# Folding the slice weights in the sort stage of a two-layer graph network kernel

## The chip, the cores and the metric

One core of a Trainium2 chip runs the whole program in one launch. The metric is the device time of one execution in microseconds (us); lower is better.

## The reference, cut to what matters

Two layers work on 3125 nodes of 256 features and 53125 edges sorted by destination. In the first layer a graph sum and a per-head mixing are added to x. Then comes the part that matters here, attention over "slices" of the nodes:

```
x_mid = (x @ W_x + b_x)                      # 256 -> 8 heads of 64
temp = clip(temperature, 0.1, 5.0)
slice_weights = softmax((x_mid @ W_slice + b_slice) / temp, axis=-1)
```

x here is the layer-normed sum. W_x, b_x, W_slice, b_slice and the temperature are inputs that don't depend on x, so per head the product W_x @ W_slice / temp (called wxs, 256 x 512 for all heads) and (b_x @ W_slice + b_slice) / temp (called bxs, one row of 512, kept on all partitions) can be worked out before any node is known. After the slices come a second layer with another pass over the edges, a mixing, and a mixture of experts.

## The kernel before, in words

The program is written engine by engine. Each stage is a function that opens a block with one instruction list for each engine; at the end of a block all engines meet. Inside it they are ordered by semaphores alone. Each engine runs its list in order. A helper `link` on VectorE (DVE) raises a semaphore after an instruction and waits for it ahead of the next.

**The stages** in order are `sort_and_first_norm` (0 to about 600 us), `first_edges` (to about 1260), `combine_first` (to 1308), `slice_weights` (1308 to 1437), `slice_attention`, `slices_back`, and then the second layer, its edges and the experts.

**The sort stage.** VectorE and TensorE (PE) work out for every edge its place in a list of tiles by destination bucket. The places of the first 48 columns of edges are ready first (`rows_of(slice(0, SL))`, L443), then 50 passes over the buckets (L448 to L451) give the rest (L456). GpSimd (POOL) then has one long loop (L351): 416 indirect DMAs, each of which scatters 128 edge records of 64 bytes to `rec_sorted` in DRAM. It waits for the zeroing of `rec_sorted` (`s_zero`) and for the first places, and once more at the 49th column for the rest. Meanwhile VectorE goes on with the first layer norm (from L458), stores z through SyncE (SP), runs a loop of five passes with products on TensorE (L469, L543), then adds z to x (L493) and builds `kv` (L496 to L510). The banks of PSUM in use are 0 to 3 for places and products, 5 for the counts, 6 for the first tile of each bucket (read last at L444) and 7 for the tile list (L539). SyncE issues all plain loads in one list (L291 to L317), then waits for z.

**The slices' stage.** Its head: SyncE loads `wxt` (64 x 8 x 257, that is W_x transposed by heads with b_x as a last column), `wslice` (64 x 64), `bslice` and `temp` (L1071 to L1074). TensorE waits for all four, folds with 24 products (L1170 to L1174, two instructions each), and VectorE scales the results into `wxs` and `bxs` (L1115 to L1124). TensorE waits for `s_ready` and only then begins its loop over 25 tiles of 125 nodes: `turn` transposes a tile (L1182) that ScalarE (ACT) has normalized (`load`, L1086); VectorE copies it to `ztr` (L1130); TensorE multiplies it by `wxs` (L1206); VectorE adds `bxs`, takes the maximum and subtracts it (L1149 to L1151); ScalarE takes the exponential (L1099); VectorE normalizes (L1135 to L1138); TensorE sums tokens and transposes the weights (L1190, L1196). ScalarE's list has `load(0)`, `load(1)`, then for tile t `load(t + 2)` ahead of the exponential of tile t.

Of the kernel before, what the change touches and what calls it, by code (L numbers as in the profile page):

```python
# [6 lines left out]
F32 = mybir.dt.float32  # L7
BF16 = mybir.dt.bfloat16
I32 = mybir.dt.int32
ALU = mybir.AluOpType  # L10
# [3 lines left out]
P = 128  # L14
N, D, E = 3125, 256, 53125
# [114 lines left out]
def bcast(ap, shape):  # L130
    return ap.to_broadcast(shape)
# [51 lines left out]
def rows(ap):  # L183

    return ap.rearrange("(t p) f -> p t f", p=NP_)


def row_to_all(ap, n, parts=P):

    return bass.AP(tensor=ap.tensor, offset=ap.offset, ap=[[0, parts], [1, n]])  # L190


def sort_and_first_norm(c):
# [3 lines left out]
    with ExitStack() as ctx:  # L197
        c.stage = ctx

        def sb(name, shape, dt=F32):  # L200
            return c.sb(name, shape, dt, ctx)
# [18 lines left out]
        last = sb("last", [NK, 1])  # L220
        off = sb("off", [KH2, ET])
        off_hl = sb("off_hl", [KH2, ET], BF16)
        hi_f = sb("hi_f", [KH2, ET])
        pick_row = sb("pick_row", [P, NK, P], BF16)
        iota_tile = sb("iota_tile", [NK, ST])
        SL, PER = 48, 10
# [1 line left out]
        sel = sb("sel", [KH2, NK, SL], BF16)  # L228
        part = sb("part", [P, NK // PER, SL])
        past = sb("past", [NK, ST])  # L230
        pos = sb("pos", [P, ET])
        posi = sb("posi", [P, ET], I32)
        lo = sb("lo", [P, ET], I32)
        hi = sb("hi", [P, ET], I32)
# [6 lines left out]
        hstd = sb("hstd", [NP_, 5 * H0])  # L241
        hr = sb("hr", [NP_, 5 * H0])
        zc = sb("zc", [NP_, 5, D])
        sq = sb("sq", [NP_, 5, D])
        zh = sb("zh", [NP_, 5, D])
        kw = sb("kw", [P, 2])
        kb = sb("kb", [P, 2])
        ks = sb("ks", [P, 2])
        vw = sb("vw", [P, D])
        vb = sb("vb", [P, D])  # L250
        kvt = sb("kvt", [P, 2, P])

        s_const = c.sem("s_const")
        s_x = c.sem("s_x")
# [28 lines left out]
        s_zh = c.sem("s_zh")  # L283
        s_zh_used = c.sem("s_zh_used")
        s_g = c.sem("s_g")
        s_kv = c.sem("s_kv")
        block = ctx.enter_context(nc.Block())

        @block.sync
        def _(sp):  # L290
            for dst, name in ((kw, "L0_mix_kln_weight"), (kb, "L0_mix_kln_bias")):  # L291
                with nc.allow_non_contiguous_dma("one column per chunk"):
                    for k in range(2):
                        sp.dma_start(dst[:, k:k + 1], a[name][k * P:k * P + P].unsqueeze(1)).then_inc(s_kv, 16)
            sp.dma_start(vw[:, :], row_to_all(a["L0_mix_vln_weight"], D)).then_inc(s_kv, 16)
            sp.dma_start(vb[:, :], row_to_all(a["L0_mix_vln_bias"], D)).then_inc(s_kv, 16)
            sp.wait_ge(s_const, 1)
            sp.dma_start(src_i[:, 0:ET - 1], a["src_cols"]).then_inc(s_src, 16)
            sp.dma_start(src_i[0:EREST, ET - 1:ET], a["src_rest"]).then_inc(s_src, 16)
            sp.dma_start(dst_i[:, 0:ET - 1], a["dst_cols"]).then_inc(s_dst, 16)  # L300
            sp.dma_start(dst_i[0:EREST, ET - 1:ET], a["dst_rest"]).then_inc(s_dst, 16)
            sp.dma_start(rec_in[:, 0:ET - 1, :], a["rec_cols"]).then_inc(s_rec, 16)
            sp.dma_start(rec_in[0:EREST, ET - 1, :], a["rec_rest"]).then_inc(s_rec, 16)
            zr = c.rec_dram.rearrange("(p s r) f -> p s (r f)", p=P, s=4)
            for s in range(4):
                sp.dma_start(zr[:, s, :], zeros[:, :]).then_inc(s_zero, 16)
            sp.dma_start(c.x[:, :, :], rows(a["x"])).then_inc(s_x, 16)
            for h in range(2):
                for to, of in enumerate((0, 2, 3, 1)):
                    sp.dma_start(c.ew3[h * MUL:h * MUL + MUL, to * MUL:(to + 1) * MUL],  # L310
                                 a["L1_gnn_fc_w3"][:, of * MUL:(of + 1) * MUL]).then_inc(s_ew, 16)
            sp.wait_ge(s_ewz, 2)
            for q in range(2):
                sp.dma_start(c.ew2[q * MUL:q * MUL + MUL, q * MUL:q * MUL + MUL], a["L1_gnn_fc_w2"]).then_inc(s_ew, 16)
            for j in range(UN):
                lo = j % 2 * MUL
                sp.dma_start(c.ew1[j * NB:j * NB + NB, j % GM // 2, lo:lo + MUL], a["L1_gnn_fc_w1"]).then_inc(s_ew, 16)  # L317
            sp.wait_ge(s_z, 1)
            sp.dma_start(rows(c.z_dram), c.z[:, :, :]).then_inc(s_zd, 16)
            sp.wait_ge(s_zd, 16)  # L320
            for h in range(2):
                sp.wait_ge(s_scat[h], 16 * ET // 2)
# [50 lines left out]
        def _(dve):  # L373
# [81 lines left out]

            rows_of(slice(SL, ET))  # L456

            dve.wait_ge(s_x, 16)  # L458
            layer_norm_stats(c, dve, link, stats, varp)
            link(v.tensor_scalar(varp[:, :], c.mv[:, :, 1], EPS, None, ALU.add))  # L460
# [52 lines left out]
        def _(pe):  # L513
# [25 lines left out]
            mm(bank[7][0:1, 0:ST], c.ones[0:NK, 0:1], past[:, :], start=True, stop=True).then_inc(s_bkt, 1)  # L539

            pe.wait_ge(s_rank_used, NK + 1)

            def products(i, first, last):  # L543
                pe.wait_ge(s_zh, i * 2 + 2)
# [477 lines left out]
def slice_weights(c, swt, tokens):  # L1022
# [5 lines left out]
    with ExitStack() as ctx:  # L1028
        c.stage = ctx

        def sb(name, shape, dt=F32):
            return c.sb(name, shape, dt, ctx)

        wxt = sb("wxt", [G, H0, D + 1])
        wslice = sb("wslice", [G, G])
        bslice = sb("bslice", [P, G])
        temp = sb("temp", [P, H0])
        rtemp = sb("rtemp", [P, H0])
        wxs = sb("wxs", [P, 2, HG])
        bxs = sb("bxs", [P, HG])  # L1040
        zr = sb("zr", [NP_, 4, D])
        zall = sb("zall", [NP_, NT, D + 1])
        ztr = sb("ztr", [P, 2, 2 * NP_])
# [3 lines left out]
        mx = sb("mx", [NP_, 2, H0])  # L1047
        tot = sb("sw_tot", [NP_, 2, H0])
        inv = sb("sw_inv", [NP_, 2, H0])
        s_w = c.sem("sl_s_w")  # L1050
        s_ones = c.sem("sl_s_ones")
        s_fold = c.sem("sl_s_fold")
        s_ready = c.sem("sl_s_ready")
        s_in = c.sem("sl_s_in")
        s_tp = c.sem("sl_s_tp")
        s_ztr = c.sem("sl_s_ztr")
# [8 lines left out]

        def heads(ap):
            return ap.rearrange("p (h g) -> p h g", h=H0)

        @block.sync
        def _(sp):  # L1070
            sp.dma_start(wxt[:, :, :], a["L0_ffn_wxt"].rearrange("(h d) f -> d h f", h=H0)).then_inc(s_w, 16)  # L1071
            sp.dma_start(wslice[:, :], a["L0_ffn_W_slice"]).then_inc(s_w, 16)
            sp.dma_start(bslice[:, :], row_to_all(a["L0_ffn_b_slice"], G)).then_inc(s_w, 16)
            sp.dma_start(temp[:, :], row_to_all(a["L0_ffn_temperature"], H0)).then_inc(s_w, 16)  # L1074
            sp.wait_ge(s_w, 64)

        @block.gpsimd
        def _(pool):
# [33 lines left out]
        def _(dve):  # L1112
            v = nc.vector
            link = Chain(dve, s_dve)
            dve.wait_ge(s_w, 64)  # L1115
            link(v.tensor_scalar(temp[:, :], temp[:, :], 5.0, 0.1, ALU.min, ALU.max))
            link(v.reciprocal(rtemp[:, :], temp[:, :]))
            dve.wait_ge(s_fold, 1)
            rt = bcast(rtemp[:, :].unsqueeze(2), [P, H0, G])
            for k in range(2):  # L1120
                v.tensor_tensor(heads(wxs[:, k, :]), heads(bank[k][:, :]), rt, ALU.mult)
            link(v.tensor_tensor(heads(bxs[:, :]), heads(bank[2][:, :]),
                                 bcast(bslice[:, :].unsqueeze(1), [P, H0, G]), ALU.add))
            v.tensor_tensor(heads(bxs[:, :]), heads(bxs[:, :]), rt, ALU.mult).then_inc(s_ready, 1)  # L1124
            dve.wait_ge(s_ready, 1)

            def turn(t, u):
                dve.wait_ge(s_tp, t + 1)
# [37 lines left out]
        @block.tensor  # L1166
        def _(pe):
            mm = nc.tensor.matmul
            pe.wait_ge(s_w, 64)
            for h in range(H0):  # L1170
                own = slice(h * G, h * G + G)
                for k in range(2):
                    mm(bank[k][:, own], wxt[:, h, k * P:k * P + P], wslice[:, :], start=True, stop=True)
                r = mm(bank[2][:, own], bcast(wxt[:, h, D:D + 1], [G, P]), wslice[:, :], start=True, stop=True)  # L1174
            r.then_inc(s_fold, 1)
            pe.wait_ge(s_ready, 1)

            def turn(t, u):
                pe.wait_ge(s_in, t + 1)
# [1576 lines left out]
def build(nc, args, out):  # L2756
    with ExitStack() as ctx:
        c = Core(nc, ctx, args, out)
        c.deg = c.sb("deg", [NP_, NT])
        with ExitStack() as graph:  # L2760
            c.ew1 = c.sb("ew1", [P, 2, P], F32, graph)
            c.ew2 = c.sb("ew2", [P, P], F32, graph)
            c.ew3 = c.sb("ew3", [P, 4 * MUL], F32, graph)
            sort_and_first_norm(c)
            c.rec = c.sb("rec", [P, ST, RF], F32, graph)
            acc = c.sb("acc0", [P, NK + 1, P + 1], F32, graph)
            first_edges(c, acc)
            combine_first(c, acc)
        with ExitStack() as slices:
            swt = c.sb("swt", [P, 4, N], F32, slices)  # L2770
            tokens = c.sb("tokens", [P, 4, D + 1], F32, slices)
            pw = c.sb("pw", [P, 4, D], F32, slices)
            slice_weights(c, swt, tokens)
            slice_attention(c, tokens, pw)
            slices_back(c, swt, pw)
        c.clear_stages()
        mix(c)
        with ExitStack() as graph:
            c.rec = c.sb("rec2", [P, ST, RF], F32, graph)
            acc = c.sb("acc1", [P, NK + 1, 4 * MUL], F32, graph)  # L2780
            second_edges(c, acc)
            second_nodes(c, acc)
        with ExitStack() as ffn:
            plan = Plan(c, ffn)
            route(c, plan)
            experts(c, plan)
# [43 lines left out]
```

## Time and profile before

| what | us |
|---|---|
| median of 3 runs | 3061.3 |
| lowest and highest run | 3055.66, 3072.02 |
| the profiled execution, its own time | 3065.09 |
| its span | 3063.4 |
| mean granted TensorE clock in it | 0.819 |

The profile is of one execution. For each engine it gives start and duration of every instruction, the idle time before it and what ended that idle time. The granted clock is a share of TensorE's full speed: 1.00 is 2.4 GHz and 0.50 is 1.2 GHz. Busy shares are means over stages with different limits, so one stage has to be read at a time.

### The profile page before, as it was taken

Reading aid. Unit: us, or ns where it says so; the run is one execution under the profiler, and the core shown is the slowest. Engines: PE = TensorE matmul, PEld = TensorE weight load, DVE = VectorE, ACT = ScalarE, POOL = GpSimd, SP = SyncE. Lnnn points to the kernel's source line nnn. Section 1 sums busy time; section 2 is a strip of 40 time slices with the busy share of each in tenths; the row PEclk is TensorE's granted clock in tenths of the full one; section 3 lists DMA queues with packets and bytes.
Section 4 is the critical chain, followed back from the end, with each engine's and each line's share of the span. In section 5 each row is a group of like instructions: output and inputs, shape, how many; then the busy total and the mean of one; then the engine's idle time right before and its main releaser. Section 6 shows DMA issues by size and latency. Waiting matters only on the chain. (4 is left out here: it accounts for less than half of the span.)

```text
span 3063.4 us, 55793 instructions
## 1 busy us (share of the span) xinstructions
PE 1980.1 (65%) x15426; PEld 1428.3 (47%) x15426; DVE 1771.4 (58%) x3515; ACT 977.5 (32%) x3085; POOL 1574.9 (51%) x1527
## 2 busy tenths in 40 slices
PE   5350000087888888788778759985666666548997
PEld 2240000044444444655634338875666666536664
DVE  7630000055555545567569968869999998674332
ACT  1000000044444444233233310005666666312332
POOL 3877777677766767000000046627777776003554
PEclk8555555589888878789889979998999999759999
DMA  4100000066655656300011169958777777052333
GB/s 151 47 5 7 6 7 6 28 210 204 197 193 191 192 188 182 66 8 19 2 40 34 36 147 255 235 133 275 230 230 234 227 230 196 3 174 70 57 55 47
DMA packets 175335, 368.94 MB, mean 120 GB/s; under 512 B 41736, under 2 KB 104443, under 8 KB 172920
## 3 DMA queue, kind: packets, MB, share of 16 engines
q1 hardware_dynamic: 104456, 212.58, 22.4%
q0 software_dynamic: 70768, 155.01, 19.9%
q8 instruction: 54, 0.88, 0.1%
q14 instruction: 57, 0.47, 0.0%
HBM read 259.29 MB, written 108.16 MB: 120 GB/s over the span
## 5 line engine op out<-in xcount | busy, mean ns | idle before, releaser
L622 POOL DMA_INDIRECT g<-z_rows,dst_all x464 | 441.8, 952 | 184.1 <-issue 133.0
L355 POOL DMA_INDIRECT rec_sorted<-rec_in,row x416 | 425.4, 1023 | 169.9 <-issue 130.7
L2078 POOL DMA_INDIRECT e_g<-y_rows,dst_all x348 | 405.2, 1164 | 164.0 <-issue 97.2
L2090 ACT ACTIVATE e_ohs<-e_oh,rec 128x64 f32<-128x64 f32 x1392 | 345.0, 334 | 201.0 <-DVE e_oh L2105 196.2
L2167 PE MATMUL bank<-e_prod,e_oh 128*64 128x128 f32 x928 | 190.8, 289 | 194.0 <-DVE e_prod L2123 194.0
L805 DVE TENSOR_TENSOR acc<-acc,bank 128x129 f32 x464 | 134.5, 290 | 297.6 <-PE bank L868 206.7
L868 PE MATMUL bank<-g,oh 128*64 128x129 f32 x1856 | 225.3, 327 | 118.9 <-DVE acc L805 97.0
L644 POOL DMA_INDIRECT far<-y_rows,dst_all x116 | 136.0, 1173 | 298.7 <-DVE mx_qt L1808 252.4
L829 PE MATMUL bank<-ident,e_attr 128*128 128x128 f32 x29 | 10.4, 358 | 410.2 <-ACT e_attr L719 410.2
L778 DVE MEMSET acc<- 128x6579 f32 x1 | 5.5, 5541 | 402.4 <-issue 402.4
L868 PEld LDWEIGHTS bank<-g,oh 128*64 128x64 f32 x1856 | 111.4, 151 | 265.7 <-issue 143.1
L745 ACT ACTIVATE g<-g,rec 128x256 f32<-128x256 f32 x464 | 208.5, 506 | 51.1 <-DMA g<-z_rows,dst_all 50.6
L2123 DVE TENSOR_TENSOR e_prod<-e_w,e_g 128x768 f32<-128x768 f32 x232 | 220.7, 951 | 0.0
L2132 DVE TENSOR_TENSOR acc<-acc,bank 128x256 f32 x464 | 193.2, 416 | 32.6 <-PE bank L2173 14.5
L2168 PE MATMUL bank<-e_prod,e_oh 128*64 128x128 f32 x928 | 208.4, 308 | 0.0
L829 PEld LDWEIGHTS bank<-ident,e_attr 128*128 128x128 f32 x29 | 4.3, 148 | 421.5 <-issue 421.5
L2007 PE MATMUL bank<-mx_work,mx_bd 128*128 128x250 f32 (+1 forms) x832 | 179.4, 374 | 27.5 <-DVE mx_work L1852 27.5
L2167 PEld LDWEIGHTS bank<-e_prod,e_oh 128*64 128x64 f32 x928 | 94.5, 143 | 208.5 <-ACT e_ohs L2090 122.5
L856 PE MATMUL bank<-ew,e_h 64*128 64x256 f32 x928 | 188.7, 488 | 0.0
L2169 PE MATMUL bank<-e_prod,e_ohs 128*64 128x128 f32 x928 | 185.9, 284 | 0.0
L2007 PEld LDWEIGHTS bank<-mx_work,mx_bd 128*128 128x128 f32 x832 | 156.3, 194 | 47.4 <-DVE mx_work L1852 29.3
L797 DVE TENSOR_TENSOR e_wout<-bank,rec 128x512 f32<-128x512 f32 x232 | 159.5, 687 | 3.1
(439 smaller groups left out, 5073.9 us busy)
## 6 DMA issues: line engine op xcount, KB each, us to landing
w_rows<-e_wout SPq DMA_DIRECT2D x116, 512.0 KB, 3.2
e_w<-w_rows SPq DMA_DIRECT2D x116, 512.0 KB, 4.0
mx_shf<-q_rows SPq DMA_DIRECT2D x192, 125.0 KB, 6.5
e_g<-g_rows SPq DMA_DIRECT2D x29, 512.0 KB
g_rows<-far POOLq DMA_DIRECT2D x14, 1024.0 KB, 8.8
ex_w<-in_L_ffn_W SPq DMA_DIRECT2D x16, 512.0 KB, 10.2
g<-z_rows,dst_all POOLq DMA_INDIRECT x464, 3.4
rec_sorted<-rec_in,row POOLq DMA_INDIRECT x416, 2.1
```

Of the source, the lines that this page charges most:

```text
L355: nc.gpsimd.indirect_dma_start(out=c.rec_dram, out_offset=bass.IndirectOffsetOnAxis(ap=row[0:n, t:t + 1], axis=0), in_=rec_in[0:n, t, :], ...
L622: nc.gpsimd.indirect_dma_start(out=slots[j % UN], out_offset=None, in_=table, in_offset=bass.IndirectOffsetOnAxis(ap=c.dst_all[:, j:j + 1] ...
L745: nc.scalar.activation(g[:, u, 0:D], g[:, u, 0:D], ACT.Copy, scale=flat(rec, j)[:, R_W:R_W + 1]).then_inc(s_weighed, 1)
L856: r = mm(bank[(2 if k % 2 == 0 else 6) + h][:, pair * 4 * MUL:(pair + 1) * 4 * MUL], h2[half, k // 2 % 2, col:col + P], w3[half, :], start ...
L868: r = mm(bank[u % 2][at, 0:P + 1], oh[:, u % (2 * OG), :], g[:, u, side * P:(side + 1) * P + 1], start=True, stop=True)
L2007: mm(bank[i % 2][:, 0:w], bd[:, half, s, :], work[:, i % 2, s * QC:s * QC + w], start=s == 0, stop=False)
L2078: nc.gpsimd.indirect_dma_start(out=g[:, u, :], out_offset=None, in_=c.y_dram, in_offset=bass.IndirectOffsetOnAxis(ap=c.dst_all[:, j:j + 1] ...
L2090: r = nc.scalar.activation(ohs[:, u % 8, d, :], oh[:, u, :], ACT.Copy, scale=flat(rec, j)[:, R_SH + 1 + d:R_SH + 2 + d])
L2123: return v.tensor_tensor(prod[:, u % 8:u % 8 + OG, 1 + 3 * kind:4 + 3 * kind, :], bcast(w[:, u:u + OG, 1 + kind:2 + kind, :], [P, OG, 3, M ...
L2132: v.tensor_tensor(flat(acc, b), flat(acc, b), bank[u % 8][:, 0:4 * MUL], ALU.add).then_inc(s_acc, 1)
L2167: mm(low[:, 0:4:2, :], one, of[:, 0:2, :], start=True, stop=False)
L2168: mm(high[:, 0:4:2, :], one, of[:, 2:4, :], start=True, stop=False)
```

## The change

Loads, products and scaling of the fold move from the head of `slice_weights` into `sort_and_first_norm`. `wxs` and `bxs` become tensors that live from the start to the end of the slices' stages. Three buffers of the sort stage share memory to make room: `hi_f` lies in `scan[0]`, `pos` in `t0`, and `wxt` in the memory of `sq` and `zh`. The four loads stand on SyncE behind the load of x and ahead of those of `ew3`. The products stand on TensorE behind L539 and L541 (the last of the places), into banks 4, 5 and 6. The scaling stands on VectorE behind the second `rows_of` (L456) and ahead of the wait for x (L458). In the slices' stage the semaphores `s_w`, `s_fold` and `s_ready` and their waits go, and SyncE has no list there any more.

```diff
@@ sort_and_first_norm @@
-        hi_f = sb("hi_f", [KH2, ET])
+        hi_f = scan[0]
-        pos = sb("pos", [P, ET])
+        pos = t0
-        sq = sb("sq", [NP_, 5, D])
-        zh = sb("zh", [NP_, 5, D])
+        sq_zh = sb("sq_zh", [NP_, 10 * D])
+        sq = sq_zh[:, 0:5 * D].rearrange("p (t f) -> p t f", t=5)
+        zh = sq_zh[:, 5 * D:10 * D].rearrange("p (t f) -> p t f", t=5)
+        wxt = sq_zh[0:G, 0:H0 * (D + 1)].rearrange("p (h f) -> p h f", h=H0)
...
             sp.dma_start(c.x[:, :, :], rows(a["x"])).then_inc(s_x, 16)
+            sp.dma_start(wxt[:, :, :], a["L0_ffn_wxt"].rearrange("(h d) f -> d h f", h=H0)).then_inc(s_sl, 16)
+            sp.dma_start(wslice[:, :], a["L0_ffn_W_slice"]).then_inc(s_sl, 16)
+            sp.dma_start(bslice[:, :], row_to_all(a["L0_ffn_b_slice"], G)).then_inc(s_sl, 16)
+            sp.dma_start(temp[:, :], row_to_all(a["L0_ffn_temperature"], H0)).then_inc(s_sl, 16)
...
             rows_of(slice(SL, ET))
+            dve.wait_ge(s_sl, 64)
+            link(v.tensor_scalar(temp[:, :], temp[:, :], 5.0, 0.1, ALU.min, ALU.max))
+            link(v.reciprocal(rtemp[:, :], temp[:, :]))
+            dve.wait_ge(s_fold, 1)
+            rt = bcast(rtemp[:, :].unsqueeze(2), [P, H0, G])
+            for k in range(2):
+                v.tensor_tensor(heads(wxs[:, k, :]), heads(bank[4 + k][:, :]), rt, ALU.mult)
+            link(v.tensor_tensor(heads(bxs[:, :]), heads(bank[6][:, :]),
+                                 bcast(bslice[:, :].unsqueeze(1), [P, H0, G]), ALU.add))
+            v.tensor_tensor(heads(bxs[:, :]), heads(bxs[:, :]), rt, ALU.mult)
             dve.wait_ge(s_x, 16)
...
             pe.wait_ge(s_rank_used, NK + 1)
+            pe.wait_ge(s_sl, 64)
+            pe.wait_ge(s_past, 1)
+            for h in range(H0):
+                own = slice(h * G, h * G + G)
+                for k in range(2):
+                    mm(bank[4 + k][:, own], wxt[:, h, k * P:k * P + P], wslice[:, :], start=True, stop=True)
+                r = mm(bank[6][:, own], bcast(wxt[:, h, D:D + 1], [G, P]), wslice[:, :], start=True, stop=True)
+            r.then_inc(s_fold, 1)
@@ slice_weights: the same lines go, with @@
-            sp.wait_ge(s_w, 64)
-            dve.wait_ge(s_w, 64)
-            v.tensor_tensor(heads(bxs[:, :]), heads(bxs[:, :]), rt, ALU.mult).then_inc(s_ready, 1)
-            dve.wait_ge(s_ready, 1)
-            pe.wait_ge(s_w, 64)
-            pe.wait_ge(s_ready, 1)
```

## Rows read from the trace of the kernel before

**Rows 1.** The profile's page: span, then busy us, share and instructions of each engine.
```profile
span 3063.4 us, 55793 instructions
PE 1980.1 (65%) x15426; PEld 1428.3 (47%) x15426; DVE 1771.4 (58%) x3515; ACT 977.5 (32%) x3085; POOL 1574.9 (51%) x1527
```
**Rows 2.** Instructions of L355, with duration min/median/max in ns, and the idle time before them.
```profile
L355 POOL DMA_INDIRECT rec_sorted<-rec_in,row x416: 867/958/6963, 44.4 to 599.6; - x139
  issue: 130.7, 415
```
**Rows 3.** Timeline of the sort stage: start, duration, engine, line, operation.
```profile
44.36 1.12 POOL L355 DMA_INDIRECT rec_sorted<-rec_in,row  x1 [39.24 <-DVE row L430]
...
78.60 0.54 DVE L430 SCALAR_TENSOR_TENSOR row<-lo,hi 128x368 int32<-128x368 int32 x1
...
205.49 0.87 DVE L510 TENSOR_SCALAR kv<-kvt 32x32 f32<-32x32 f32 x4
...
599.58 0.87 POOL L355 DMA_INDIRECT rec_sorted<-rec_in,row  x1 [0.30 <-issue]
607.32 0.12 POOL L712 MEMSET g<- 128x16 f32 x1 [6.87 <-POOLq L197]
```
**Rows 4.** Timeline of the slices' head: start, duration, engine, line, operation, idle before it.
```profile
1308.94 0.69 SPq L1071 DMA_DIRECT2D wxt<-in_L_ffn_wxt  x1
...
1309.63 0.58 ACT L1086 ACTIVATE zr<-x,shift,rstd 125x256 f32<-125x256 f32 x1
...
1310.61 0.58 ACT L1086 ACTIVATE zr<-x,shift,rstd 125x256 f32<-125x256 f32 x1
...
1315.02 1.11 PE L1173 MATMUL bank<-wslice,wxt 64*128 64x64 f32 x4 [9.79 <-DMA temp<-in_L_ffn_temperature]
...
1325.63 1.29 DVE L1121 TENSOR_TENSOR wxs<-bank,rtemp 128x512 f32<-128x512 f32 x2 [10.22 <-PE bank L1174]
1326.83 0.68 DVE L1122 TENSOR_TENSOR bxs<-bank,bslice 128x512 f32<-128x512 f32 x1
1327.55 0.69 DVE L1124 TENSOR_TENSOR bxs<-bxs,rtemp 128x512 f32<-128x512 f32 x1
...
1328.29 1.09 PE L1182 MATMUL bank<-ident,zr 125*128 125x125 f32 x4 [2.78 <-DVE bxs L1124]
1329.08 0.76 DVE L1130 COPY ztr<-bank 128x250 f32<-128x250 f32 x2 [0.84 <-PE bank L1182]
...
1329.55 3.04 PE L1206 MATMUL bank<-wxs,ztr 128*125 128x512 f32 x4 [0.16 <-DVE ztr L1130]
...
1336.74 1.88 PE L1206 MATMUL bank<-wxs,ztr 128*125 128x512 f32 x4
```
**Rows 5.** Windows: busy us of each engine, granted clock (PEclk), DMA share, GB/s.
```profile
1321.00:1325.00 4.00, 4.00 (x21) 4.00 (x21) 0.00 (x0) 0.00 (x0) 0.00 (x0) 0.50 0.01 4
...
1331.00:1332.00 1.00, 1.00 (x2) 0.33 (x1) 0.00 (x0) 0.00 (x0) 0.00 (x0) 0.64 0.00 0
1332.00:1334.00 2.00, 2.00 (x8) 0.92 (x6) 1.33 (x2) 0.00 (x0) 0.00 (x0) 1.00 0.00 0
...
1461.00:1462.00 1.00, 1.00 (x6) 0.56 (x6) 0.00 (x0) 0.00 (x0) 0.00 (x0) 0.78 0.00 0
```
**Rows 6.** Timeline of SyncE's queue in the sort stage: its first load after x.
```profile
9.09 38.38 SPq L310 DMA_DIRECT2D ew<-in_L_gnn_fc_w  x1
```
**Rows 7.** Timeline of the sort stage: scatters of GpSimd beside long VectorE instructions.
```profile
69.85 6.95 DVE L451 TENSOR_TENSOR pos<-pos,bank 128x368 f32<-128x368 f32 x11
...
71.08 0.96 POOL L355 DMA_INDIRECT rec_sorted<-rec_in,row  x1 [0.31 <-issue]
...
104.88 6.83 DVE L464 TENSOR_TENSOR z<-x,mv 125x6400 f32<-125x6400 f32 x1
105.58 6.96 POOL L355 DMA_INDIRECT rec_sorted<-rec_in,row  x1 [0.31 <-issue]
```
**Rows 8.** Windows, GpSimd alone: length, busy us and count, clock, DMA share, GB/s.
```profile
79.00:210.00 131.00, 105.93 (x83) 0.50 0.10 30
210.00:600.50 390.50, 293.00 (x307) 0.50 0.04 7
```

More of the change, by code:

```diff
@@ L251, in sort_and_first_norm @@
         kvt = sb("kvt", [P, 2, P])
+        wslice = sb("wslice", [G, G])
+        bslice = sb("bslice", [P, G])
+        temp = sb("temp", [P, H0])
+        rtemp = sb("rtemp", [P, H0])
+        wxs, bxs = c.wxs, c.bxs
         s_const = c.sem("s_const")
@@ L285, in sort_and_first_norm @@
         s_g = c.sem("s_g")
+        s_sl = c.sem("s_sl")
+        s_fold = c.sem("s_fold")
         s_kv = c.sem("s_kv")
@@ L456, in _, with heads @@
             rows_of(slice(SL, ET))
+            def heads(ap):
+                return ap.rearrange("p (h g) -> p h g", h=H0)
+            dve.wait_ge(s_sl, 64)
[8 more added lines that the diff above has]
+            v.tensor_tensor(heads(bxs[:, :]), heads(bxs[:, :]), rt, ALU.mult)
             dve.wait_ge(s_x, 16)
@@ L1032, in sb @@
             return c.sb(name, shape, dt, ctx)
[L1034 to L1040, printed above, removed]
+        wxs, bxs = c.wxs, c.bxs
         zr = sb("zr", [NP_, 4, D])
@@ L1049, in slice_weights @@
         inv = sb("sw_inv", [NP_, 2, H0])
-        s_w = c.sem("sl_s_w")
         s_ones = c.sem("sl_s_ones")
-        s_fold = c.sem("sl_s_fold")
-        s_ready = c.sem("sl_s_ready")
         s_in = c.sem("sl_s_in")
@@ L1067, in heads @@
             return ap.rearrange("p (h g) -> p h g", h=H0)
[L1069 to L1074, printed above, removed]
-            sp.wait_ge(s_w, 64)
         @block.gpsimd
@@ L1114, in _ @@
             link = Chain(dve, s_dve)
-            dve.wait_ge(s_w, 64)
[L1116 to L1123, printed above, removed]
-            v.tensor_tensor(heads(bxs[:, :]), heads(bxs[:, :]), rt, ALU.mult).then_inc(s_ready, 1)
-            dve.wait_ge(s_ready, 1)
             def turn(t, u):
@@ L1168, in _ @@
             mm = nc.tensor.matmul
-            pe.wait_ge(s_w, 64)
[L1170 to L1175, printed above, removed]
-            pe.wait_ge(s_ready, 1)
             def turn(t, u):
@@ L2759, in build @@
         c.deg = c.sb("deg", [NP_, NT])
+        fold = ExitStack()
+        c.wxs = c.sb("wxs", [P, 2, H0 * G], F32, fold)
+        c.bxs = c.sb("bxs", [P, H0 * G], F32, fold)
         with ExitStack() as graph:
@@ L2775, in build @@
             slices_back(c, swt, pw)
+        fold.close()
         c.clear_stages()
```

## The prediction

> **What bounds the kernel now.** I read the page first, then the two stretches that the change touches. The page [rows 1] names no single bound: TensorE is busy for 65% of the span, VectorE 58%, GpSimd 51%, so the bound changes by stage, and each stage ends for all engines together. A microsecond therefore counts where it lies on the chain of its own stage, and nowhere else.
>
> In the sort stage I read the instructions of the scatter line and the timeline. GpSimd's 416 scatters run from 44.4 us to 600.5 us with a median of 0.958 us, and before 415 of them it idles for "issue" only, 130.7 us in all [rows 2]: it waits for nobody between its first scatter and its last. The next stage begins at 607.3 us [rows 3]. VectorE has its last work of the stage done at 205.49 + 0.87 = 206.4 us [rows 3]. So GpSimd alone sets the end, and whatever VectorE and TensorE do there has 600.5 − 206.4 = 394 us of cover.
>
> In the slices' stage I read the timeline of the head. All engines are free at about 1308.9 us. ScalarE has the first tile ready at 1309.63 + 0.58 = 1310.2 us and the second at 1310.61 + 0.58 = 1311.2 us. TensorE does not take them: it waits 9.8 us for the last of the loads, folds from 1315.02 to about 1325.6, waits 2.78 us for VectorE's scaling, and transposes the first tile at 1328.29 us; its first product with wxs starts at 1329.55 us [rows 4]. Behind that TensorE is nearly always busy to the end of the stage. The reader is to see that loads, fold and scaling stand one behind the other on the chain of this stage, while the tile itself had been waiting for 18 us.
>
> **The change part by part.**
>
> (1) What goes at the slices' head. After the change the first transposes can start at 1310.2 us. The second turn stands ahead of the first product in TensorE's list and needs the second tile, ready at 1311.2 us. Both turns together took 1.09 us at half clock, 0.55 us each [rows 4], so the second one is issued by about 1311.75 us. VectorE's copy of the first tile (0.38 us, half of 0.76 [rows 4]) is done by then: 1310.2 + 0.55 + 0.1 + 0.38 = 1311.2. The first product with wxs starts at about 1311.75 us in place of 1329.55: **−17.8 us**. What is late next is ScalarE's second tile, no longer a load. Bounds: 18.1 us if nothing but the first tile held it (1328.29 − 1310.2), 17.0 us if an engine needs some more tenths to begin.
>
> (2) TensorE's clock at the head. The granted clock was 0.50 (1.2 GHz) all through the fold, 4.00 us busy in the 4 us from 1321, and rose to 1.00 (2.4 GHz) only between 1331 and 1332, some 3.4 us after the transposes of 1328.29 [rows 4, 5]. So the fold did not lift the clock for the loop, and taking it away takes no warmth away. If the clock again rises 3.4 us after the first transposes, it does so at 1313.7 to 1315, which is what a plain shift by 17.8 gives (1331.7 − 17.8 = 1313.9): 0 us. Bounds: earlier by so much that the first products (3.04 us at half clock, 1.88 at full [rows 4]) run fast, −1.2 us; at a later restart, of the products from 1456, it rose only in the window from 1461 [rows 5], some 5.5 us after the start: 2.1 us more of half clock, in which half the work is lost, +1.0 us. I take 0, since the same instructions made the rise before.
>
> The Trainium skill, "TensorE: Matmul & The Clock Gate" (What's actually happening), says that the throttled clock is the default and that sustained activity of the array releases it. Read simply, that rule speaks against the change, as it takes 10 us of activity away ahead of the loop. Here the row decides against that reading, since the clock stood at 0.50 for the whole fold. By the rule the loss would be that of the rival on the clock below; by the row it is nothing.
>
> (3) The four loads on SyncE in the sort stage. They stand ahead of 26 small loads (L310 to L317), and the first load behind x held SyncE for 38.38 us, from 9.09 to 47.5 us [rows 6]. All that the start of the scatters waits for is issued ahead of it. The four issues lie at 0.69 us at most each [rows 4], so SyncE's later ones come up to 2.8 us later; the first that needs them is VectorE at L489, behind its five passes, and its whole chain has 394 us of cover. Cost 0; without that cover 2.8 us. The data is needed at about 77 us. At the slices' head the last of it had landed 6.1 us after the first issue (1315.0 − 1308.9 [rows 4]), so even issued behind the 47.5 us it is there by 54 us.
>
> (4) The fold on TensorE in the sort stage. It stands behind the last places. It lasted 10.2 to 10.6 us at half clock [rows 4] and would last half of that at full clock; nobody but VectorE waits for it.
>
> (5) The wait and the scaling on VectorE. Behind it are queued the first layer norm, z, the store of z, the five passes, L493 and kv. The second part of the places, the only thing that GpSimd still waits for, stands ahead of the wait: it is written at 78.60 + 0.54 = 79.1 us, and GpSimd asks for it at its 49th scatter, 44.36 + 48 x 1.26 = 105 us (0.96 and 0.30 idle for each [rows 2, 3]). VectorE's delay is 5 to 10.6 us for the fold plus 2.8 us for the scaling (1.29 + 0.68 + 0.69 and small ones [rows 4]), 8 to 14 us. It lies in the 394 us. Cost 0; without the cover up to 14 us.
>
> (6) GpSimd beside VectorE. This is the one way in which VectorE's new work reaches the bound of the stage. A scatter beside L464, which reads two tensors of SBUF, took 6.96 us in place of 0.96, while one beside L451, which reads one from PSUM, kept its 0.96 us [rows 7]. Of the four scaling instructions three read PSUM like L451, and one (L1124, 0.69 us [rows 4]) reads SBUF twice like L464. It can hold one scatter for 0 to 0.69 us; the two small ones on temp add up to 0.4 us at most. I take +0.4 us. Besides, VectorE's long instructions move by some 8 to 14 us against the scatters' rhythm of 1.26 us. They cost GpSimd 105.93 − 83 x 0.954 = 26.7 us now, with 0.954 = 293.00/307 [rows 8]; none is added, but where in a scatter each begins changes: −1 to +1 us, taken as 0.
>
> The Trainium skill, "SBUF — State Buffer" (Who interferes with whom), has the rule for this: a VectorE instruction with two SBUF inputs contends with a GpSimd instruction that reads SBUF, one with at most one such input does not. The trace agrees, with 6.96 against 0.96 us. If all four scaling instructions did contend, the cost would be up to 2.8 us in place of 0.4.
>
> (7) Shared buffers. hi_f, pos and wxt have their earlier readers behind them in program order on the same engines or by (5)'s wait. 0 us.
>
> **The sum.** −17.8 + 0 + 0.4 = −17.4 us. Against the profiled execution: 3065.1 − 17.4 = 3047.7 us. That execution is 3.8 us above the median of the three runs, 3061.3, and 2.1 us above their mean, 3063.0; from the median I would get 3043.9. I predict 3045.6, from the mean, as three runs that lie from 3055.7 to 3072.0 don't fix their middle better.
>
> **The rivals.**
>
> *Part of the gain is given back at the head* (chance 0.2). With the fold gone, TensorE and VectorE meet their loops right behind the barrier, and something that ran beside the fold, such as the fetching of the loops' instructions, could show. For it: the fold's 13 us of waits hid whatever came there. Against it: ScalarE, which has no fold in its list, has its second instruction out by 1309.6. The nearest price is that of a load from DRAM, up to 6.1 us [rows 4] on one or both of the engines one behind the other: a gain of 8 to 14 us, 3049 to 3055 us.
>
> *The clock stays low in the loop* (chance 0.04, the one that ends slower). The place is the loop of the slices; the mechanism is that the fold's activity was a condition of the rise at 1331.7 after all. Each microsecond of half clock on a busy TensorE loses half, so the gain of 17.4 us is eaten when the rise comes 35 us later than in the case above; the loop lasts about 108 us, so the worst is 54 − 17 = +37 us, 3098 us, and from 65 us of low clock on it is slower by over 0.5% (17.4 + 15.3 = 32.7, twice). Against it: in part (2) the clock rose in a few microseconds from products of this same kind, with 10 us of fold before it that had not lifted it.
>
> *The change does not do what it says* (chance 0.03): the next thing at the head is late anyway, for instance if the barrier of the stage rather than the loads holds TensorE. TensorE's idle time ended by the load and by VectorE's scaling [rows 4] speaks against it. 3061 us.
>
> *More than the sum* (chance 0.06): the clock rises before the first product and the scatters fall better, −17.8 − 1.2 − 1 = −20 us, 3043 us.
>
> **How the numbers follow.** The forecast itself has 0.67. About 0.5%, 15.3 us, is what a measurement of this kernel can tell from no change. The forecast's 17.4 us lies only just above that line, and medians of runs that scatter over 16 us can hide the 2 us between: of its 0.67 I give 0.52 to faster and 0.15 to same. Of the first rival 0.03 goes to faster and 0.17 to same; the third goes to same, the fourth to faster, the clock to slower. Faster 0.61, same 0.35, slower 0.04. The range: down to a median of 3057 less 20, 3037; up to the far end of the first rival, 3055.6. That leaves out the clock, most of the third rival and the tails.
>
> **What would show it.** In the changed kernel's profile: TensorE's first transposes of the slices at 1.3 us behind the stage's start, with ScalarE's zr as the releaser; first product some 17.8 us earlier relative to the stage's start; clock at 1.00 about 3.4 us behind the transposes; last scatter ending at 600.5 within 1.5 us; VectorE's end of the sort stage at 214 to 220 us in place of 206.4; fold at about 77 us, ended well ahead of 90. It is wrong if the first scatter starts later than 44.4, if the last one ends more than 2 us later, or if the length of the slices' stage shrinks by less than 15 us.

## The result and the profile after

The changed kernel takes 3019.26 us (median of 4 runs, 3011.12 to 3033.35) against 3058.48 us before (4 runs). The ratio is 0.9874, 95% interval 0.9849 to 0.9899: **39 us faster**, where 17 were forecast, and the time lies below the forecast range of 3037 to 3055.6 us. Run again later it gave 3026.42 us (7 runs) against 3054.7 us (28 runs), ratio 0.9898 [0.9868, 0.9927], 28 us faster. So the gain is 28 to 39 us, and the forecast misses 11 to 22 us of it.

The page after, its span and busy times, answers to [rows 1]:

```profile
span 3013.4 us, 55774 instructions
PE 1936.1 (64%) x15426; PEld 1403.8 (47%) x15426; DVE 1773.3 (59%) x3515; ACT 976.1 (32%) x3085; POOL 1573.0 (52%) x1527
```

VectorE, ScalarE and GpSimd do the same work to 2 us; TensorE is busy for 44 us less on the same 15426 instructions. In the profiled executions 50 us are gone. To see where, take the first instruction of each stage in the two timelines. The kernel before (TensorE's first transposes of the combining stage, SyncE's first load of the slice attention; the others stand in [rows 3, 4]):

```profile
1255.26 0.66 PE L991 MATMUL bank<-ident,acc 128*128 128x128 f32 x2 [2.81 <-PEq L657]
...
1437.64 0.38 SPq L1260 DMA_DIRECT2D wfx<-in_L_ffn_W_fx  x1
```

The changed kernel:

```profile
598.02 0.87 POOL L368 DMA_INDIRECT rec_sorted<-rec_in,row  x1 [0.30 <-issue]
605.76 0.12 POOL L747 MEMSET g<- 128x16 f32 x1 [6.87 <-POOLq L197]
...
1232.47 0.66 PE L1026 MATMUL bank<-ident,acc 128*128 128x128 f32 x2 [2.89 <-PEq L692]
...
1284.66 0.14 POOL L1097 MEMSET zall<- 125x25 f32 x1 [51.23 <-POOLq L947]
...
1395.78 0.39 SPq L1259 DMA_DIRECT2D wfx<-in_L_ffn_W_fx  x1
```

| stretch | before | after | difference |
|---|---|---|---|
| sort stage, to the memset of g | 607.3 | 605.8 | −1.5 |
| first edge stage | 647.9 | 626.7 | **−21.2** |
| combining stage | 53.7 | 52.2 | −1.5 |
| slices' stage, to the attention's first load | 128.7 | 111.1 | **−17.6** |
| the rest | 1625.8 | 1617.6 | −8.2 |

The slices' stage gives what was forecast. The edge stage, in which the change touches nothing, gives more than that. The 8.2 us of the rest are chance: in a second profile of the unchanged kernel (before_again, below) that stretch lasted 1615.0 us.

The slices' head after, from the timeline; it answers to [rows 4]:

```profile
1284.84 0.60 ACT L1104 ACTIVATE zall<-x,shift,rstd 125x256 f32<-125x256 f32 x1 [1.25 <-POOL zall L1097]
1285.34 0.58 ACT L1104 ACTIVATE zr<-x,shift,rstd 125x256 f32<-125x256 f32 x1
...
1285.98 0.68 PE L1181 MATMUL bank<-ident,zr 125*128 125x125 f32 x2 [5.04 <-ACT zr L1104]
...
1286.96 0.68 PE L1181 MATMUL bank<-ident,zr 125*128 125x125 f32 x2 [0.31 <-ACT zr L1104]
...
1287.44 3.29 PE L1205 MATMUL bank<-wxs,ztr 128*125 128x512 f32 x4
```

ScalarE's zr now releases TensorE. The first product with wxs starts 2.8 us behind the stage's first instruction, against 1329.55 − 1308.94 = 20.6 before: 17.8 us less.

The fold in the sort stage: what VectorE does behind the places, the scatters beside it, and VectorE's last instruction of the stage:

```profile
78.92 0.54 DVE L443 SCALAR_TENSOR_TENSOR row<-lo,hi 128x368 int32<-128x368 int32 x1
...
86.29 1.29 DVE L480 TENSOR_TENSOR wxs<-bank,rtemp 128x512 f32<-128x512 f32 x2 [6.51 <-PE bank L575]
87.50 0.68 DVE L481 TENSOR_TENSOR bxs<-bank,bslice 128x512 f32<-128x512 f32 x1
88.21 0.69 DVE L483 TENSOR_TENSOR bxs<-bxs,rtemp 128x512 f32<-128x512 f32 x1
...
215.32 0.73 DVE L537 TENSOR_SCALAR kv<-kvt 32x32 f32<-32x32 f32 x4
```

```profile
44.10 1.12 POOL L368 DMA_INDIRECT rec_sorted<-rec_in,row  x1 [38.99 <-DVE row L443]
...
86.08 0.96 POOL L368 DMA_INDIRECT rec_sorted<-rec_in,row  x1 [0.30 <-issue]
87.34 0.96 POOL L368 DMA_INDIRECT rec_sorted<-rec_in,row  x1 [0.31 <-issue]
88.60 1.13 POOL L368 DMA_INDIRECT rec_sorted<-rec_in,row  x1 [0.30 <-issue]
```

All of it lies under the scatters, which end at 598.9 us.

### The profile page after: what moved, and what is told of

Read it like the earlier page. It is cut to its first block and busy times, and to the rows that moved or that the text cites. A ratio compares the mean times of both kernels' runs of the same rounds, so it can differ in the third digit from the quotient of the medians.

```text
span 3013.4 us, 55774 instructions
## 1 busy us (share of the span) xinstructions
PE 1936.1 (64%) x15426; PEld 1403.8 (47%) x15426; DVE 1773.3 (59%) x3515; ACT 976.1 (32%) x3085; POOL 1573.0 (52%) x1527
## 5 line engine op out<-in xcount | busy, mean ns | idle before, releaser
L903 PE MATMUL bank<-g,oh 128*64 128x129 f32 x1856 | 213.0, 307 | 135.0 <-DVE acc L840 105.4
L891 PE MATMUL bank<-ew,e_h 64*128 64x256 f32 x928 | 174.2, 455 | 0.0
```

Source lines behind the costliest of these rows:

```text
L903: r = mm(bank[u % 2][at, 0:P + 1], oh[:, u % (2 * OG), :], g[:, u, side * P:(side + 1) * P + 1], start=True, stop=True)
```

## The experiments

The edge loop runs 29 rounds of 16 tiles. In each tile TensorE sums messages into a bank, and VectorE adds the bank to `acc`, at a bucket whose number it first reads into a register. Three things could make this stage shorter. **A**: chance, in where TensorE's clock falls and rises. **B**: the tensors of that stage lie 6 KB per partition elsewhere. **C**: the sort stage's added instructions push all later ones of their engine to other places in its list. Two controls and two halves of the change were run first.

**The kernel before, again.** No edit.

> The kernel before, unchanged, for a second profile. From the first scatter's stage end (GpSimd's memset of g) to the first transposes of the combining stage the first edge stage lasted 647.9 us before and 626.6 us in the changed kernel, though the change touches nothing in it. Theory A (chance: where TensorE's clock falls and rises differs from execution to execution): this second profile can show the edge stage anywhere from 627 to 648 us, as likely below 638 as above. Theories B (the moved memory) and C (the moved instructions): it is again 640 to 650 us, and the time is within 0.3% of the kernel before.

Measured: 3055.93 us (10 runs), ratio 1.0004 [0.9981, 1.0027]; edge stage 650.5 us, just outside the 640 to 650 that B and C expected.

**The memory part alone.** Before, with

```diff
-        hi_f = sb("hi_f", [KH2, ET])
-        pos = sb("pos", [P, ET])
+        hi_f = scan[0]
+        pos = t0
...
+        c.wxs = c.sb("wxs", [P, 2, H0 * G], F32, fold)
+        c.bxs = c.sb("bxs", [P, H0 * G], F32, fold)
```

> The kernel before with only the memory part of the change: wxs and bxs allocated at the start, so that every later tensor of the sort and edge stages lies 6 KB per partition elsewhere, and hi_f, pos, sq and zh sharing memory; fold and loads stay at the slices' head. Theory B (placement in memory speeds the edge stage): edge stage 622 to 632 us, total 20 to 25 us under before. Theories A and C: edge stage as before, total within 6 us of before.

Measured: 3056.45 us (10 runs), ratio 1.0011 [0.9991, 1.0030]; edge stage 655.4 us, 24 to 33 us away from what B expected. B falls.

**Both folds.** The changed kernel, with the old head put back ahead of the slices' loop:

```diff
+            sp.dma_start(wxt[:, :, :], a["L0_ffn_wxt"].rearrange("(h d) f -> d h f", h=H0)).then_inc(s_w, 16)
...
+            pe.wait_ge(s_w, 64)
+            for h in range(H0):
...
+            dve.wait_ge(s_ready, 1)
```

> The changed kernel, but the slices' stage loads, folds and scales once more at its head as before, so the sort stage and the memory are those of the changed kernel and the gain at the head is given back (17.6 us by the two profiles). Theory C (the instructions added to the sort stage speed the edge stage by moving the later code) and theory B: edge stage 622 to 632 us, total 20 to 25 us under before. Theory A: total within 6 us of before on the median, edge stage scattered. If it is C and not B, memory_only stays at before and this one doesn't.

Measured: 3044.91 us (10 runs), ratio 0.9972 [0.9945, 0.9999], 10 us under before, with a spread of 3028.78 to 3064.42. Its slices' stage is that of the kernel before (129.2 us), its edge stage 645.6 us. So the sort stage's half of the change has a gain of its own, of less than the 20 us of the first two profiles. Both forecasts were missed: C's 622 to 632 us and 20 to 25 us of gain, and A's total within 6 us of before.

**The changed kernel, again.** No edit.

> The changed kernel, unchanged, for a second profile. Slices' stage 111 us, 17.6 less than before, by every theory. Theory A: edge stage anywhere from 627 to 648 us. B and C: 620 to 633 us, total 36 to 42 us under before.

Measured: 3026.42 us (7 runs), against 3054.7; slices' stage 111.4 us; edge stage 646.0 us and not 626.7. C's 620 to 633 us and its 36 to 42 us of total gain were missed, and the edge stage lies where A put it. So chance (A) has a part too: windows of the edge stage of the changed kernel, first and second profile, with the granted clock 0.93 and 0.84:

```profile
613.00:1229.00 616.00, 477.92 (x3497) 259.26 (x3497) 327.15 (x812) 276.24 (x750) 440.04 (x464) 0.93 0.64 199
```

```profile
613.00:1229.00 616.00, 514.99 (x3429) 279.54 (x3429) 321.99 (x789) 271.28 (x743) 434.93 (x458) 0.84 0.61 195
```

What tells the two groups of kernels apart is an idle time of VectorE. In the edge loop it makes a set of one-hots (oh, which mark the local node of each edge) ahead of every fourth addition to acc, so four times a round. Behind three of the four the addition starts after 0.53 us, or when TensorE is ready. Behind the first one of a round, right after the loop has jumped back, it mostly waits for "issue" (in 21 to 26 of some 26 rounds of the kernel before). The kernel before (second profile), then the changed one:

```profile
879.18 0.43 DVE L784 TENSOR_TENSOR oh<-iota,rec 128x256 f32<-128x256 f32 x1 [0.31 <-issue]
880.78 0.29 DVE L805 TENSOR_TENSOR acc<-acc,bank 128x129 f32 x1 [1.17 <-issue]
```

```profile
747.64 0.43 DVE L819 TENSOR_TENSOR oh<-iota,rec 128x256 f32<-128x256 f32 x1 [0.31 <-issue]
748.94 0.29 DVE L840 TENSOR_TENSOR acc<-acc,bank 128x129 f32 x1 [0.87 <-issue]
```

Its mean over some 27 rounds, taken from the timeline between 645 and 1225 us, is 1.28 to 1.32 us in before, before_again and memory_only, and 0.82 to 0.95 us in both_folds, after and after_again. The view of waits, from 640 to 1225 us, shows VectorE's "issue" idle and how long TensorE waits for the additions. The first is 13 to 26 us less in all three profiles with the longer list; the second is not always, and was 105.4 us from 645 us on in the changed kernel's first profile. Before, again:

```profile
PE bank L868 <- DVE acc L805: 101.9, 154, 1.4
DVE acc L805 <- issue: 76.3, 143, 1.5
```

The changed kernel, second profile:

```profile
PE bank L903 <- DVE acc L840: 78.7, 130, 1.0
DVE acc L840 <- issue: 60.2, 142, 1.4
```

The trace also times VectorE's register instructions, which these views leave out, and they say what the idle time is made of. Ahead of each addition VectorE reads the bucket's number into a register (`value_load`, L802). That read takes 0.30 us at most places of a round. The first of a round takes 1.00 to 1.05 us on average in the profiles of before, before_again and memory_only, and 0.56 to 0.63 us in those of both_folds, after and after_again. Loading instructions from DRAM in every round is not the reason: in the 480 us from 690, some 21 rounds, the queue that brings instructions moved three packets, in the kernel before and in the changed one alike.

```profile
q14 instruction: 3, 0.02, 0.0%
```

TensorE waits for these additions. The next three kernels split the head from the sort stage, and VectorE's list from TensorE's.

**The slices' half alone.** Before, without loads, fold and scaling. The kernel leaves the fold out: GpSimd fills wxs and bxs with zeros.

```diff
+            nc.gpsimd.memset(wxs[:, :, :], 0.0).then_inc(s_ready, 1)
+            nc.gpsimd.memset(bxs[:, :], 0.0).then_inc(s_ready, 1)
...
-            dve.wait_ge(s_ready, 1)
+            dve.wait_ge(s_ready, 2)
...
-            for h in range(H0):
```

> The kernel before with only the slices' half of the change: no loads, no fold, no scaling at the head, and none in the sort stage. It leaves the fold out: wxs and bxs are zeros set by GpSimd, so the slice weights are uniform. Theory D (the forecast's own mechanism, the head is worth 17.8 us and nothing else is systematic but what the sort stage adds): slices' stage 111 to 113 us against 129, edge stage as before at 645 to 656 us, total 15 to 19 us under before, that is about 3038 against 3055. Theory C (the instructions added to the sort stage are worth some 10 us more in the edge stage) expects the same here, since the sort stage is untouched; it falls if this kernel is 25 us or more under before.

Measured: 3036.7 us (7 runs) against 3055.47, ratio 0.9932 [0.9913, 0.9951], 18.8 us under. Slices' stage 111.6 us, edge stage 649.6 us, idle time 1.31 us. The forecast's own mechanism is worth what the forecast said, and it leaves the edge stage alone.

**Seven empty instructions on VectorE in the sort stage.** Before, with

```diff
             rows_of(slice(SL, ET))
+            for _ in range(7):
+                dve.nop().then_inc(s_pad, 1)
```

> The kernel before with seven empty instructions on VectorE in the sort stage, at the place where the change puts its seven, and nothing else. Theory C1 (the extra 10 us come from where VectorE's later instructions lie, seen as an idle time of about 1.3 us by 'issue' ahead of every 13th of 16 additions in the edge loop): that idle time goes or shrinks from 19 to 25 occurrences to under 8, TensorE's longest waits for VectorE fall from 1.4 to 1.0 us, total 5 to 15 us under before, with a spread of over 20 us as in both_folds. Theory C2 (it is TensorE's added list) and theory A (chance): the 1.3 us idle times stay at 19 or more, total within 5 us of before.

Measured: 3041.4 us (10 runs), ratio 0.9945 [0.9930, 0.9960], **14 us under before for seven instructions that do nothing**. Idle time 1.00 us, edge stage 636.8 us. The idle time shrank but stayed as frequent, TensorE's longest wait fell from 1.4 to 1.2 us and not to 1.0, and the spread was 15.6 us, not over 20: C1 had the time right and these details wrong.

**96 empty instructions on TensorE.** Before, with `for _ in range(96): pe.nop().then_inc(s_pad, 1)` where the change has its fold.

> The kernel before with 96 empty instructions on TensorE in the sort stage, as many as the fold's 48 weight loads and 48 products, and nothing on VectorE. Theory C1: VectorE's 1.3 us idle times stay at 19 or more in the edge loop, total within 5 us of before. Theory C2: total 5 to 15 us under before.

Measured: 3052.09 us (10 runs), ratio 0.9993 [0.9976, 1.0010]; idle time 1.30 us, edge stage 652.7 us. The length of TensorE's list does not do it.

**The same seven at the end of VectorE's list.** Behind `kv`, where VectorE then idles for nearly 400 us, so that no other instruction of the sort stage moves in time:

```diff
                     v.tensor_scalar(c.kv[own, k, own], kvt[own, k, own], 1.0 / N, None, ALU.mult)
+            for _ in range(7):
+                dve.nop().then_inc(s_pad, 1)
```

> The kernel before with seven empty instructions on VectorE at the very end of its list in the sort stage, where it is idle for 390 us, so no other instruction of that stage moves. Theory C1 (the place of the edge loop's instructions alone): as pad_dve7, idle ahead of the addition about 1.0 us, total 10 to 16 us under before. Rival C3 (something in the sort stage that the seven shift in time): idle 1.28 to 1.32 us, total within 5 us of before.

Measured: 3041.38 us (9 runs), ratio 0.9947 [0.9925, 0.9969], 15 us under; idle time 1.06 us, edge stage 635.5 us. So no shift in time inside the sort stage is needed: that seven more instructions stand in VectorE's list ahead of the edge loop is enough.

**Two, and 64.** As the first pad, with other counts.

> The kernel before with two empty instructions on VectorE in the sort stage. Theory C1, with a fall in steps by instruction: idle between 1.1 and 1.3 us, total 0 to 8 us under before. If any shift at all does it: idle under 1.05 us and total 10 to 16 us under before.

> The kernel before with 64 empty instructions on VectorE in the sort stage. Theory C1 with a period that divides 64: idle 1.28 to 1.32 us, total at before. Without such a period, as the four padded forms of the changed kernel suggest (0.75 to 1.02 us): idle 0.75 to 1.05 us, total 8 to 20 us under before.

Measured: with two, 3055.8 us, ratio 0.9990 [0.9971, 1.0009], idle 1.31 us, edge stage 658.1 us, nothing gained. With 64, 3034.89 us, ratio 0.9936 [0.9916, 0.9956], 22 us under where at most 20 were expected, idle 1.02 us, edge stage 629.0 us. Here the addition waited for TensorE in 15 of 27 rounds and for "issue" in 12.

**More of them in the changed kernel.** 8, 16, 32 and 57 on top of the change's own seven, in search of a better kernel and of a period.

> The changed kernel with 8 more empty instructions on VectorE in the sort stage. Idle by 'issue' ahead of the addition behind one of the four one-hots of a round in the edge loop: 1.28 to 1.32 us in the five kernels with VectorE's list as before, 1.00 with seven more, 0.82 to 0.95 in the three with the change's. Theory C1 (only the place of VectorE's instructions sets it): 8 more change this idle time again, by 0.1 us or more, or move it to another of the four, and the time goes with it, by some 10 us for each 0.4 us. If it falls to 0.53, the common value, the total is 3005 to 3020. Rival C3 (the seven real instructions help by something else, such as the later start of the layer norm): idle stays at 0.82 to 0.95, total 3015 to 3030.

> The same with 16 more. Theory C1: the idle time differs again from the changed kernel's 0.82 to 0.95, total from 3005 to 3040 by it. Rival C3: idle 0.82 to 0.95, total 3015 to 3030.

> The same with 32 more. Theory C1: as with 16; if the places repeat after 32, idle and total are the changed kernel's. Rival C3: idle 0.82 to 0.95, total 3015 to 3030.

> The same with 57 more, so that VectorE's list is 64 longer than in the kernel before. Theory C1, if the places repeat after 64: idle back at 1.28 to 1.32 us and total at before less the head alone, 3034 to 3040. C1 without such a period, and C3: another value, or 0.82 to 0.95 and 3015 to 3030.

| added | us (runs) | ratio to before | idle us | edge stage us |
|---|---|---|---|---|
| 8 | 3019.45 (4) | 0.9891 [0.9845, 0.9937] | 0.75 | 634.3 |
| 16 | 3024.98 (6) | 0.9923 [0.9894, 0.9951] | 1.02 | 629.6 |
| 32 | 3016.73 (4) | 0.9899 [0.9869, 0.9929] | 0.86 | 623.6 |
| 57 | 3023.55 (8) | 0.9911 [0.9884, 0.9937] | 0.94 | 635.9 |

None differs from the changed kernel (0.9898, 0.9874) by more than the intervals. All four totals lie in the 3015 to 3030 us that C3, the rival that gives the gain to the seven real instructions, expected; the idle time left its 0.82 to 0.95 us with 8 and with 16. These four alone would not have told C1 from C3; seven empty instructions in the kernel before did. A return to 1.3 us after 64 more than before did not come, so no period of 64 is there, and the 10 us for each 0.4 us of idle that the expectation gave is not seen within this group. None is a better kernel that could be told from the change.

## Why the prediction was right and wrong

**(1) The head, −17.8 us: right.** The first product came 17.8 us earlier in its stage (20.6 to 2.8), and the stage shrank by 17.6. ScalarE's second tile is what is late next, as said; head_only gives 18.8 us for this step alone in the timed runs.

**(2) The clock at the head, 0 us: right within its bounds.** It rose between 1290 and 1291, some 4.3 us behind the first transposes and not 3.4, and 3.3 us in place of 3.04 were spent in the first products. Windows after:

```profile
1286.00:1291.00 5.00, 4.69 (x11) 2.37 (x12) 1.08 (x3) 3.18 (x5) 0.00 (x0) 0.57 0.00 0
1291.00:1294.00 3.00, 1.66 (x4) 0.37 (x2) 2.90 (x6) 1.07 (x3) 0.00 (x0) 1.00 0.00 0
```

The rival on the clock falls: the fold was no condition of the rise.

**(3), (4), (5) The work in the sort stage under GpSimd's cover: right.** SyncE's issue of wxt took 38.35 us, as L310's first load did before, and the data was there when TensorE asked. The fold ran from 77.0 to 86.2 us, 9.2 us, between the two bounds. The layer norm began at 88.82 in place of 79.06, and VectorE ended its stage at 216.1 in place of 206.4, inside the forecast 214 to 220.

**(6) GpSimd beside VectorE, +0.4 us: right in kind, 0 to 0.2 in size.** L483 reads SBUF twice, and the one scatter that began while it ran took 1.13 us in place of 0.96; the two beside the instructions that read PSUM kept 0.96. In the changed kernel's second profile a scatter began 0.01 us ahead of L483 and also kept its 0.96 us. The rule of the Trainium skill, "SBUF — State Buffer" (Who interferes with whom), on two SBUF inputs agrees with the first profile; in the second the same pair of instructions showed no delay. The stage ended 1.5 us earlier in one profile; over all profiles it ended between 604.5 and 610.3 us with and without the change, so neither sign is shown.

**The step that failed is in the sum**, which had only the terms of the two stages that the diff touches, and in (5), which said "Cost 0" of VectorE's added instructions because they have cover where they stand. That is true of their time. It is not true of their number: seven more instructions in VectorE's list ahead of the edge loop shorten an idle time in every round of that loop, and that loop has no cover. TensorE waits for these additions, and GpSimd in turn for TensorE's release of its buffers: from 645 to 1225 us that last wait comes to 44 to 56 us in the first group below and to 16 to 46 us in the second. In the six profiles of kernels whose list has none or two more (before, before_again, memory_only, head_only, pad_pe96, pad_dve2) the edge stage lasts 648 to 658 us, the idle time is 1.28 to 1.32 us, and the first read of a bucket's number in a round takes 1.00 to 1.05 us. In the ten profiles with seven or more it lasts 624 to 646 us, the idle time is 0.75 to 1.06 us and that read 0.50 to 0.76 us. The groups do not meet. The timed runs put the term at 10 us (both_folds), 14 (pad_dve7), 15 (pad_end7) and 22 (pad_dve64). With the head's 18 that makes 28 to 40 us, and 28 and 39 were measured.

The rival "more than the sum" had the sign and neither place nor size; its cause, a clock that rises before the first product, did not happen.

**How much of it is the clock.** The granted clock of the edge stage is 0.83 to 0.86 in the six and 0.83 to 0.93 in the ten, so it has to be held equal. Two profiles of each group stood at 0.83. The stage lasted 655.4 and 658.1 us in memory_only and pad_dve2, and 645.6 and 646.0 us in both_folds and after_again: 9 to 13 us less without any help of the clock, as a saving of 0.3 to 0.5 us in each of 29 rounds would give (9 to 15 us). TensorE was busy for the same time in both. The stage without its ends, memory_only and both_folds:

```profile
616.00:1260.00 644.00, 526.89 (x3494) 285.48 (x3492) 323.96 (x811) 276.14 (x749) 442.38 (x464) 0.83 0.62 189
612.00:1247.00 635.00, 528.54 (x3496) 285.11 (x3494) 326.80 (x813) 276.25 (x749) 440.54 (x464) 0.83 0.62 193
```

The means of the groups (652 and 634 us) lie 18 us apart, and the rest of that goes with a clock that is higher in most of the ten.

**What stays open.** That the count of VectorE's earlier instructions sets the idle time is shown, and that most of it is the first read behind the loop's jump. Why that read is slower or faster by the place of the loop in the list is not shown. Nor is it shown whether the higher clock follows from the shorter idle time or is chance. Chance there is within one kernel: the two profiles of the changed kernel, at 0.93 and 0.84, differ by 19 us in the edge stage, and its seven later timed runs took 3009 to 3017 us at a mean clock of 0.830 to 0.837 and 3026 to 3039 us at 0.815 to 0.818. Of the first result's 39 us the clock may hold the 11 by which the second is smaller; this is not shown.

## What to carry to other kernels

Work that depends on no data of the pass belongs under the longest stretch that another engine bounds, and the gain at its old place can be read off the timeline to a microsecond. But a loop whose engine waits for "issue" in every round can be sensitive to how many instructions stand ahead of it, as this one was, so an edit of one stage can move the time of another: compare all stages, and repeat the profile of each kernel before a difference of 20 us is explained, with profiles of equal clock side by side. When such an effect is suspected, a few empty instructions where the engine idles anyway test it.

## What was not expected of the hardware

Seven empty instructions on VectorE, 400 us or more ahead of the loop, made the kernel 14 to 15 us faster; two did nothing; 96 on TensorE did nothing.

TensorE's clock fell while the fold ran without a gap. Windows of the changed kernel's sort stage:

```profile
77.00:78.00 1.00, 1.00 (x10) 0.98 (x9) 0.80 (x2) 0.00 (x0) 0.86 (x1) 1.00 0.07 8
78.00:79.00 1.00, 1.00 (x10) 1.00 (x8) 0.93 (x4) 0.00 (x0) 0.69 (x2) 0.77 0.04 8
79.00:80.00 1.00, 1.00 (x6) 1.00 (x6) 0.75 (x3) 0.00 (x0) 0.69 (x2) 0.50 0.00 0
80.00:82.00 2.00, 2.00 (x11) 2.00 (x11) 0.00 (x0) 0.00 (x0) 1.68 (x2) 0.50 0.04 8
```

It came to the fold at 2.4 GHz, from bf16 products of 368 columns and one in f32 of 464, and stood at 1.2 GHz from 79 us on, with TensorE busy all the time on products of 64 rows by 64 columns in f32. The Trainium skill, "TensorE: Matmul & The Clock Gate" (What's actually happening), says that activity releases the throttle. Here TensorE was busy without a gap for 9.2 us while the clock fell to 0.50 and stayed there, and for 10 us at 0.50 in the fold of the kernel before [rows 4, 5].
